# Rotary halves kept feature-major in a two-head-per-buffer attention and FFN kernel: products on whole halves, packing by DMA, contexts in two buffers

## Chip, cores, metric

One core of a Trainium2 chip runs the whole program; the metric is the device time of one launch in microseconds, setup of the weights included. The kernel before took 2349.39 us (median of three runs, 2348.72 to 2353.3).

## What is computed

Eight batches of 512 tokens x 512 features go through one adaLN transformer block: latent attention with 16 heads, then a feed-forward layer with eight low-rank experts, of which two are gated in per token. Cut to what matters:

```python
h = layernorm(x) * (1 + ca) + sa
kv_c = h @ W_kvd + b_kvd                    # 512 -> 128
q_c  = h @ W_qd + b_qd                      # 512 -> 384
k = concat([heads(kv_c @ W_ku + b_ku, 128), rope(heads(kv_c @ W_kr + b_kr, 64))])
q = concat([heads(q_c @ W_qu + b_qu, 128), rope(heads(q_c @ W_qr + b_qr, 64))])
v = heads(kv_c @ W_vu + b_vu, 128)
probs = softmax(causal(q @ k.T / sqrt(192)))
x = x + ga * ((probs @ v) @ W_o + b_o)
x = x + gb * ffn(layernorm(x) * (1 + cb) + sb)
# rope(t): t1, t2 = halves of 32; [t1*cos - t2*sin, t2*cos + t1*sin]
```

## The kernel before, in words

**Precision.** Every float32 product is made of three fp32r matmuls (`three`, L481): each operand is a HI part, rounded by ScalarE's copy, and a LO part, the rest, subtracted by VectorE (`hi_of` L869, `lo_of` L1138).

**Absorbed weights.** A prologue multiplies W_qu and W_ku of each head (`wp`, 384 x 128) and W_vu and W_o (`wvo`, 128 x 512), splits them and stores them in DRAM. A head's unrotated score is then `query(j)` (nine matmuls of 512 columns, `wp` against the query latent `qcT`) against the key latent `kvT`; a context is taken from the latent itself (`kvr`) and `project` applies `wvo`: 12 matmuls of 512 columns for each of four token tiles, summed over the four heads of a group.

**Loops.** Batches (8) over groups of heads (4, `GH` = 4 heads each). The engines each run their own program in a hand-written order; `Place` only counts semaphores. PSUM has four banks `mb` in a ring, taken by everything that `m` counts, and four banks `sk` for scores. A block on PE may start when the bank four blocks back has been read (`m_bank`, L474).

**A head on PE.** `score(j, i)` for query tile i (five matmuls each over (i+1)*128 keys: three for the latent part, two for the rotary part `q2` x `kk`), then, after VectorE's minimum and bias (L1211, L1214), ScalarE's exponential (L909), VectorE's reciprocal (L1222) and GpSimd's `normalise` (L1688), `turn(j, i)` transposes the probabilities, and `context(j)` multiplies them with the values. The scores of head j+1 run among the turns of head j.

**Rotary part before.** `rotate(g, t, k)` (PE L517, VectorE L1164, GpSimd L1675) makes, for token tile t and queries (k = 0, 260 columns, ten matmuls with the bias row; the last four columns are a shift for the softmax) or keys (k = 1, 256 columns, four matmuls), the token-major product for the four heads of a group. VectorE multiplies with cosines and sines (three products, and one for the shift), GpSimd adds twice into `rq`. `rope(j, k)` (PE L549) then transposes four tiles per head back to feature-major, and ScalarE and VectorE split it into `q2` and `kk`. The eight `rotate` blocks of group g+1 stand in heads 1 and 2 of group g, `rope` two heads ahead. `ready` (VectorE L1184) copies the group's shifts to `cb` and its bias to `qbg`; ScalarE's `query(0)` waits for it.

**Projection before.** All heads of a group write one buffer `cxT`; the four `project` blocks of group g stand in head 0 of group g+1 (those of the last group after it), before `context(0)` overwrites the buffer. `wvo` is single: SyncE loads the next 2 MB after `project(3)` (L371 to L375).

**Tail of a batch.** `project(t)` for the last group, the residual and second layernorm (`gated`, `residual_stats`, `normed` on VectorE, `residual` and `rstd_of` on GpSimd), the first two heads' `query` and `rope` of the next batch, `feature` transposes, `score(0, i)` of the next batch, then experts and base layer.

## Time and profile before

| | us |
|---|---|
| median of three runs | 2349.39 |
| profiled execution, its own time | 2347.21 |
| its span, first to last instruction | 2345.4 |
| mean granted TensorE clock | 0.979 |

The profile's page gives the busy time of each engine and the span in slices; the windows give the same for chosen stretches, so that one batch can be read stage by stage; the timeline gives single instructions by start. On PE the mean duration of a matmul is longer than the distance to the next one, as they overlap: distances between starts are used. The DMA table gives the median time from issue to landing of each kind of load.

### The profile page before, as it was taken

What the parts mean: (1) busy time and instruction counts of PE and PEld (TensorE: products, weight loads), DVE (VectorE), ACT (ScalarE), POOL (GpSimd) and SP (SyncE); (2) the same over time, 40 slices, a digit from 0 to 9 for tenths busy, and PEclk for the clock granted to TensorE, in tenths of its full rate; (3) what the DMA queues carried; (4) which work ended last, traced back from release to release, by engine and by line L of the source; (5) the groups of instructions that cost most, each with busy time, mean ns of one, the idle gap of its engine ahead of it and who ended that gap; (6) DMA issues with size and microseconds to landing.
All of it is one profiled execution on the core that took longest, in us unless ns stands there. A gap on an engine that the chain in (4) does not pass through costs nothing.

```text
span 2345.4 us, 36186 instructions
## 1 busy us (share of the span) xinstructions
PE 2199.8 (94%) x12834; PEld 1869.2 (80%) x12834; DVE 1610.3 (69%) x5019; ACT 916.6 (39%) x2286; POOL 871.5 (37%) x1174
## 2 busy tenths in 40 slices
PE   5879999999999999999999999999999999999987
PEld 1258888788878888788888888788887888788876
DVE  4348776677776776677866777777766778667763
ACT  2225443344533444244434445334442444334441
POOL 2124333344334332443433442444424434444422
PEclk8889999999999999999999999999999999999997
DMA  8961222332232221322233222332222222332222
GB/s 325 373 207 42 77 77 104 120 115 77 78 135 97 79 82 68 122 100 77 84 122 133 77 77 95 118 104 77 77 99 105 94 90 86 143 91 85 84 65 106
DMA packets 80131, 256.23 MB, mean 109 GB/s; under 512 B 10097, under 2 KB 10257, under 8 KB 77905
## 3 DMA queue, kind: packets, MB, share of 16 engines
q1 hardware_dynamic: 76368, 242.00, 29.6%
q0 software_dynamic: 3584, 11.91, 1.4%
q8 instruction: 104, 1.70, 0.3%
q14 instruction: 75, 0.61, 0.1%
HBM read 222.81 MB, written 31.08 MB: 108 GB/s over the span
## 4 chain that ended last, share of the span: by engine, by line
PE 59%; DVE 23%; ACT 10%; issue 3%; DMA 3%; POOL 1%; SPq 0%; POOLq 0%; DVEq 0%
PE mb L483 12%; PE mb L485 12%; PE mb L484 11%; DVE pT L1228 4%; PE sk L483 4%; DVE sk L1211 4%; PE sk L485 4%; PE sk L484 4%; ACT pr L909 3%; PE mb L582 3%; PE mb L555 2%; DVE nb L1214 2%; DMA acc<-in_wmod 2%; PE sk L570 2%; PE sk L571 2%
## 5 line engine op out<-in xcount | busy, mean ns | idle before, releaser
L1688 POOL TENSOR_TENSOR pr<-pr,rsm 128x128 f32<-128x128 f32 (+3 forms) x512 | 369.6, 723 | 1021.5 <-DVE rsm L1222 1019.8
L909 ACT ACTIVATE pr<-sk,nb 128x128 f32<-128x128 f32 (+3 forms) x512 | 270.3, 528 | 466.2 <-DVE nb L1214 465.9
L916 ACT ACTIVATE pT<-mb 128x128 fp32r<-128x128 f32 (+3 forms) x512 | 212.6, 435 | 150.9 <-PE mb L582 141.5
L1211 DVE CUSTOM_DVE_ANT_0 sk<-sk,cst 128x128 f32<-128x128 f32 (+3 forms) x512 | 250.4, 489 | 8.4 <-PE sk L571 6.9
L1228 DVE TENSOR_TENSOR pT<-mb,pT 128x128 fp32r<-128x128 f32 (+3 forms) x512 | 237.4, 483 | 26.5 <-ACT pT L916 23.2
L1681 POOL TENSOR_TENSOR rr<-rr 128x256 f32<-128x256 f32 x256 | 191.4, 748 | 137.4 <-DVE rr L1180 134.3
L582 PE MATMUL mb<-cst,pr 128*128 128x128 f32 x1280 | 213.3, 276 | 14.3 <-DVE q L1143 9.5
L876 ACT ACTIVATE qa<-mb,qbg 128x512 fp32r<-128x512 f32 x128 | 87.7, 685 | 344.9 <-PE mb L485 189.1
L483 PE MATMUL mb<-wvo,cxT 128*128 128x512 f32 x512 | 211.6, 413 | 6.5 <-DVE acc L1242 3.2
L485 PE MATMUL mb<-wvo,cxT 128*128 128x512 f32 x512 | 202.2, 395 | 0.0
L484 PE MATMUL mb<-wvo,cxT 128*128 128x512 f32 x512 | 202.2, 395 | 0.0
L1145 DVE SCALAR_TENSOR_TENSOR qa<-mb,qbg,qa 128x512 fp32r<-128x512 f32 x128 | 96.0, 750 | 148.0 <-ACT qa L876 147.8
L1682 POOL TENSOR_TENSOR rr<-rr 128x256 f32<-128x256 f32 x256 | 191.7, 749 | 0.0
L483 PE MATMUL sk<-kvT,qa 128*128 128x128 f32 (+3 forms) x512 | 190.7, 372 | 0.0
L582 PEld LDWEIGHTS mb<-cst,pr 128*128 128x128 f32 x1280 | 150.7, 140 | 40.6 <-DVE q L1143 14.1
L555 PE MATMUL mb<-cst,rr 128*128 128x128 f32 x1024 | 150.3, 277 | 32.0 <-POOL rr L1682 18.5
L483 PE MATMUL mb<-pT,kvr 128*128 128x512 f32 (+3 forms) x512 | 161.5, 315 | 8.7 <-DVE pT L1228 8.7
L555 PEld LDWEIGHTS mb<-cst,rr 128*128 128x128 f32 x1024 | 120.4, 142 | 60.9 <-issue 21.5
L483 PE MATMUL mb<-qcT,wp 128*128 128x512 f32 x384 | 157.8, 411 | 10.4 <-DVE kk L1143 9.0
L485 PE MATMUL sk<-kvT,qa 128*128 128x128 f32 (+3 forms) x512 | 165.9, 324 | 0.0
L484 PE MATMUL sk<-kvT,qa 128*128 128x128 f32 (+3 forms) x512 | 165.6, 323 | 0.0
L485 PE MATMUL mb<-pT,kvr 128*128 128x512 f32 (+3 forms) x512 | 165.0, 322 | 0.0
(211 smaller groups left out, 5784.1 us busy)
## 6 DMA issues: line engine op xcount, KB each, us to landing
wvo<-wvo_d SPq DMA_DIRECT2D x33, 2048.0 KB, 7.9
wp<-wp_d SPq DMA_DIRECT2D x130, 384.0 KB, 3.2
wr<-wr_d SPq DMA_DIRECT2D x33, 780.0 KB, 4.3
xn<-in_x SPq DMA_DIRECT2D x16, 1024.0 KB, 9.2
pT<-base_d SPq DMA_DIRECT2D x8, 2048.0 KB, 7.5
rr<-in_heads_w SPq DMA_DIRECT2D x16, 576.5 KB, 8.1
cxT<-ff_d SPq DMA_DIRECT2D x8, 1056.0 KB, 10.3
wvo_d<-cxT SPq DMA_DIRECT2D x16, 512.0 KB, 8.4
```

The source lines that it names most:

```text
L483: nc.tensor.matmul(o, a[HI], b[HI], start=first, stop=False, skip_group_check=True)
L484: nc.tensor.matmul(o, a[HI], b[LO], start=False, stop=False, skip_group_check=True)
L485: return nc.tensor.matmul(o, a[LO], b[HI], start=False, stop=last, skip_group_check=True)
L555: mm = nc.tensor.transpose(ps[:, t * P:(t + 1) * P], rq[:, k, t, j * P:(j + 1) * P], idf)
L582: mm = nc.tensor.transpose(ps[:, k * P:(k + 1) * P], pr[:, j % 2, o + k * P:o + (k + 1) * P], idf)
L909: nc.scalar.activation(pr[:, j % 2, o:o + w], sk[i][:, 0:w], ACT.Exp, bias=nb[:, j % 2, i:i + 1], scale=-1.0, accum_out=sm[:, j % 2, i:i + ...
L916: nc.scalar.activation(pTv[:, HI, 0:i + 1, i * P:(i + 1) * P], mb[pl.slot("m")][:, 0:w].rearrange("p (k n) -> p k n", n=P), ACT.Copy).then ...
L1211: nc.vector.tensor_tensor_reduce(ps, ps, maskt[:, S - w:S], -SCALE, 3.0e38, ALU.add, ALU.min, nmx[:, j % 2, i:i + 1]).then_inc(s_min, 1)
L1228: nc.vector.tensor_tensor(pTv[:, LO, at[0], at[1]], mb[pl.slot("m")][:, 0:w].rearrange("p (k n) -> p k n", n=P), pTv[:, HI, at[0], at[1]], ...
L1681: nc.gpsimd.tensor_tensor(o[:, :, 0, :], a, r, ALU.add)
L1682: nc.gpsimd.tensor_tensor(o[:, :, 1, :], a, r, ALU.add).then_inc(rotated, 1)
L1688: nc.gpsimd.tensor_tensor(pr[:, j % 2, o:o + w], pr[:, j % 2, o:o + w], rsm[:, j % 2, i:i + 1].broadcast_to([P, w]), ALU.mult).then_inc(p_ ...
```

## The change

It touches the rotary part, the place of the projections, and what follows from both.

- **`spin(n, kind, half)`** replaces `rotate`: weights are stationary (`wr` or `wk`, columns reordered by halves over the four heads), the latent moves with 512 columns. Queries take nine matmuls for a half, keys three. Biases are added by VectorE from a column. VectorE makes two products of a half (with cosines and with sines, 128 x 512). `spin_sum` on GpSimd subtracts and adds, `spun` on ScalarE makes the HI part, `spin_lo` on GpSimd the LO part. `rope` is gone. SyncE's `pack(n)` moves a head's 32 partitions of both halves by four transfers into `q2` and `kk`; `score(j, 0)` waits for them on `pack_in`.
- **`shift`/`shiftT`**: the shifts of all 16 heads are made once per batch, nine matmuls of 512 columns with 16 output rows, four small transposes, one copy to `cb`. `ready`, `qbg`, `cbn`, `grp_ready` are gone. The bias step L1214 becomes a `tensor_scalar`.
- **Contexts** of even groups go to `hT`, of odd ones to `cxT` (`cxs[n % 2]`).
- **Projections** of group g stand, in groups 1 and 2, one each in heads 1, 2 (two) and 3 of the next group; in the last group in heads 0 (three) and 1. `after_project` on SyncE loads the next `wvo` behind `project(3)` as before.
- **`spin`** of group g+1 stands in heads 0 and 1 of group g; for the next batch's first group, from the last head on.
- SyncE's program is written after PE's, with absolute counts (`told`).
- The prologue has three row jobs fewer; the DMA descriptor scratch size is given.

```diff
-            def rotate(g, t, k, new=False):
...
+            def spin(n, kind, half, new=False):
+
                 ps = m_bank()
...
+                cols = slice(half * HF, (half + 1) * HF)
+                if kind == QQ:
+                    if half == 0:
+                        pe.wait_ge(wr_in, 16 * (n + 1))
...
                     for m in range(NM):
...
+                        mm = three(ps[:, :], [wr[:, hl, m, cols] for hl in (HI, LO)], [qcT[:, hl, m, :] for hl in (HI, LO)], m == 0, m == NM - 1)
...
+                    o = n % NG * KW + half * HF
+                    mm = three(ps[:, :], [wk[:, hl, o:o + HF] for hl in (HI, LO)], [kvT[:, hl, :] for hl in (HI, LO)], True, True)
...
+            def shift():
+
+                ps = m_bank()
+                for m in range(NM):
+                    mm = three(ps[0:NH, :], [gsp[:, hl, m, :] for hl in (HI, LO)], [qcT[:, hl, m, :] for hl in (HI, LO)], m == 0, m == NM - 1)
...
             def score(j, i, after_y=False):
 
                 if i == 0:
                     pe.wait_ge(m_free, pl.since(("q", j % 2)))
+                    pe.wait_ge(pack_in[j % 2], 64 * (pl.at("s") // (2 * NT) + 1))
```

PE's order in a group (`n` counts groups over all batches, `h0 = 4n`); GpSimd, ScalarE and VectorE follow it:

```diff
+            def group(n, first, last, more):
...
                 turn(0, 0)
                 turn(0, 1)
                 if first:
...
                     turn(0, 2)
...
                     turn(0, 3)
-                    query(2)
+                    query(h0 + 2)
                     for i in range(NT):
                         score(1, i, after_y=True)
...
+                    spin(n + 1, KK, 0)
+                    spin(n + 1, KK, 1)
+                    spin(n + 1, QQ, 0)
+                elif not last:
                     score(1, 0)
                     score(1, 1)
+                    spin(n + 1, KK, 0)
+                    turn(0, 2)
                     score(1, 2)
+                    spin(n + 1, KK, 1)
+                    turn(0, 3)
+                    score(1, 3)
+                    query(h0 + 2)
+                    spin(n + 1, QQ, 0)
+                else:
+                    score(1, 0)
+                    score(1, 1)
+                    project(0)
                     turn(0, 2)
...
+                    score(1, 2)
+                    turn(0, 3)
+                    score(1, 3)
                     project(1)
...
+                    query(h0 + 2)
                     project(2)
...
+                context(n, 0)
...
                 score(2, 0)
                 score(2, 1)
                 if not last:
...
+                    spin(n + 1, QQ, 1)
+                else:
+                    project(3)
                 turn(1, 2)
                 score(2, 2)
...
                 turn(1, 3)
                 score(2, 3)
...
+                if not first and not last:
+                    project(0)
...
+                query(h0 + 3)
+                context(n, 1)
...
                 turn(2, 3)
                 score(3, 3)
+                if not first and not last:
+                    project(1)
                 if not last:
...
+                    query(h0 + 4)
                 elif more:
                     latent(1)
-                context(2)
+                if not first and not last:
+                    project(2)
+                context(n, 2)
...
                 if not last:
-                    query(1)
+                    query(h0 + 5)
                     turn(3, 2)
                     score(0, 0)
                     score(0, 1)
                     turn(3, 3)
-                    rope(1, 0)
                     score(0, 2)
-                    rope(1, 1)
                     score(0, 3)
+                    if not first:
+                        project(3)
...
             def batch(b, more):
...
                 for t in range(NT):
...
                     project(t)
...
                 if more:
...
+                    shift()
+                    query(NH * (b + 1))
+                    shiftT()
+                    query(NH * (b + 1) + 1)
```

SyncE, VectorE, ScalarE and GpSimd:

```diff
+            def pack(n):
+
+                k, rows = n % 2, slice(n % GH * 32, (n % GH + 1) * 32)
+                sp.wait_ge(rot_lo, 4 * (n // GH + 1))
+                if n >= 2:
+                    sp.wait_ge(s_full, NT * (n - 1))
+                for l in range(2):
+                    to = slice(64 * l, 64 * l + 64)
+                    sp.dma_start(q2[to, k, :].bitcast(F32), qr[rows, l, :, :].bitcast(F32)).then_inc(pack_in[k], 16)
+                    sp.dma_start(kk[to, k, :, :].bitcast(F32).rearrange("p l s -> p (l s)"),
+                                 kr[rows, :, :, :].bitcast(F32).rearrange("p h l s -> p h (l s)")).then_inc(pack_in[k], 16)
...
+            def group(n, first, last, more):
+                h0 = GH * n
+                if first:
+                    after_query(h0 + 2)
+                    pack(h0 + 3)
+                    batch_loads(n // NG, more)
+                else:
+                    pack(h0 + 3)
+                    after_query(h0 + 2)
+                if not last:
+                    after_spin(n + 1)
+                else:
+                    after_project(n - 1)
+                if not last or more:
+                    after_query(h0 + 3)
+                if not last:
+                    pack(h0 + 4)
+                    pack(h0 + 5)
+                    after_query(h0 + 4)
+                    after_query(h0 + 5)
+                    pack(h0 + 6)
+                    if not first:
+                        after_project(n - 1)
...
+            def spun(n, kind):
+
+                act.wait_ge(rot_sum, told["unit", kind, n])
+                for k in range(2):
+                    if n:
+                        act.wait_ge(pack_in[k], 128 * n)
+                for half in range(2):
+                    dst = qr[:, HI, half, :] if kind == QQ else kr[:, half, HI, :]
+                    nc.scalar.activation(dst, tmp[:, kind, half, :], ACT.Copy).then_inc(rot_hi, 1)
...
+                nc.vector.scalar_tensor_tensor(out=tmp[:, kind, half, :], in0=src, scalar=b, in1=cost, op0=ALU.add, op1=ALU.mult)
+                nc.vector.scalar_tensor_tensor(out=tmp[:, kind, 3 - half, :], in0=src, scalar=b, in1=sint, op0=ALU.add, op1=ALU.mult).then_inc(m_free, 1)
...
+            def spin_sum(n, kind):
+
+                pool.wait_ge(m_free, told["spin", kind, n, 1])
+                pool.wait_ge(m_free, told["spin", kind, n, 0])
+                t = tmp[:, kind, :, :]
+                nc.gpsimd.tensor_tensor(t[:, 0, :], t[:, 0, :], t[:, 2, :], ALU.subtract).then_inc(rot_sum, 1)
+                nc.gpsimd.tensor_tensor(t[:, 1, :], t[:, 1, :], t[:, 3, :], ALU.add).then_inc(rot_sum, 1)
+
+            def spin_lo(n, kind, half):
+
+                pool.wait_ge(rot_hi, told["unit", kind, n] - 1 + half)
+                dst = [qr[:, hl, half, :] if kind == QQ else kr[:, half, hl, :] for hl in (HI, LO)]
+                nc.gpsimd.tensor_tensor(dst[LO], tmp[:, kind, half, :], dst[HI], ALU.subtract).then_inc(rot_lo, 1)
...
                 normalise(1, 2)
...
+                if not last:
+                    spin_sum(n + 1, KK)
                 normalise(1, 3)
...
+                    spin_lo(n + 1, KK, 0)
+                    spin_lo(n + 1, KK, 1)
+                normalise(2, 2)
+                if not last:
+                    spin_sum(n + 1, QQ)
+                normalise(2, 3)
...
+                    spin_lo(n + 1, QQ, 0)
+                    spin_lo(n + 1, QQ, 1)
                 normalise(3, 0)
```

## Rows read from the trace of the kernel before

**Rows 1.** The page: busy us, share of the span, instructions of each engine.

```profile
PE 2199.8 (94%) x12834; PEld 1869.2 (80%) x12834; DVE 1610.3 (69%) x5019; ACT 916.6 (39%) x2286; POOL 871.5 (37%) x1174
```

**Rows 2.** Windows of one batch: length, busy us (instructions) per engine, PEclk, DMA share, GB/s.

```profile
995.30:1040.70 45.40, 44.27 (x292) 39.73 (x290) 36.91 (x122) 23.10 (x61) 24.28 (x33) 1.00 0.40 134
769.60:825.80 56.20, 55.34 (x342) 48.95 (x342) 40.64 (x131) 24.27 (x64) 22.52 (x32) 1.00 0.24 81
825.80:882.00 56.20, 55.32 (x342) 48.91 (x342) 40.63 (x131) 24.27 (x64) 22.51 (x32) 1.00 0.24 81
882.00:939.00 57.00, 54.72 (x307) 46.17 (x306) 38.57 (x111) 26.44 (x64) 12.98 (x17) 1.00 0.20 70
939.00:956.60 17.60, 17.60 (x105) 15.31 (x104) 13.85 (x37) 0.60 (x1) 12.67 (x16) 1.00 0.39 143
956.60:995.30 38.70, 33.72 (x194) 28.03 (x193) 24.78 (x85) 11.85 (x25) 11.36 (x15) 1.00 0.30 114
```

**Rows 3.** Timeline, PE, in a middle group: start, us, engine, line, op, out<-in.

```profile
805.67 0.28 PE L483 MATMUL mb<-wr,qcT 128*128 128x260 f32 x1
...
806.88 0.49 PE L582 MATMUL mb<-cst,pr 128*128 128x128 f32 x3
...
808.09 0.28 PE L483 MATMUL mb<-wk,kvT 128*128 128x256 f32 x1
...
808.57 0.60 PE L582 MATMUL mb<-cst,pr 128*128 128x128 f32 x4
```

**Rows 4.** The same near the end of that group; in brackets idle before it.

```profile
812.49 1.07 PE L555 MATMUL mb<-cst,rr 128*128 128x128 f32 x8
813.32 0.48 PE L483 MATMUL mb<-pT,kvr 128*128 128x512 f32 x1
...
815.45 0.33 PE L582 MATMUL mb<-cst,pr 128*128 128x128 f32 x1
816.17 0.44 PE L582 MATMUL mb<-cst,pr 128*128 128x128 f32 x2 [0.40 <-DVE q L1143]
816.99 0.47 PE L483 MATMUL mb<-qcT,wp 128*128 128x512 f32 x1 [0.38 <-DVE kk L1143]
```

**Rows 5.** Groups by line and shape, VectorE and GpSimd: busy us, mean ns, idle before.

```profile
L1214 DVE SCALAR_TENSOR_TENSOR nb<-nmx,cb 128x1 f32<-128x1 f32 x512 | 134.4, 262 | 18.0
...
L1145 DVE SCALAR_TENSOR_TENSOR qa<-mb,qbg,qa 128x512 fp32r<-128x512 f32 x128 | 96.0, 750 | 148.0 <-ACT qa L876 147.8
...
L1284 DVE TENSOR_SCALAR ve<-mv 128x1 f32<-128x1 f32 x32 | 4.9, 153 | 1.1
...
L1702 POOL TENSOR_TENSOR acc<-acc,xn 128x512 f32<-128x512 f32 x32 | 42.4, 1325 | 29.7 <-DVE acc L1275 29.7
```

**Rows 6.** Timeline, PE, in the tail of a batch.

```profile
956.57 0.39 PE L483 MATMUL mb<-qcT,wp 128*128 128x512 f32 x1
...
958.44 0.40 PE L485 MATMUL mb<-qcT,wp 128*128 128x512 f32 x1
960.50 1.06 PE L555 MATMUL mb<-cst,rr 128*128 128x128 f32 x8 [1.66 <-POOL rr L1682]
...
965.76 0.66 PE L555 MATMUL mb<-cst,rr 128*128 128x128 f32 x4 [1.59 <-DVE q L1143]
967.15 1.95 PE L491 MATMUL mb<-cst,xn 128*128 128x128 f32 x12 [0.74 <-DVE kk L1143]
```

**Rows 7.** DMA issues: count, KB each, median us from issue to landing.

```profile
wvo<-wvo_d SPq DMA_DIRECT2D x33, 2048.0 KB, 7.9
...
wvo_d<-cxT SPq DMA_DIRECT2D x16, 512.0 KB, 8.4
...
out_y<-xn SPq DMA_DIRECT2D x32, 256.0 KB, 2.0
```

**Rows 8.** Timeline, PE, at the end of the prologue.

```profile
172.26 3.65 PE L555 MATMUL mb<-cst,rr 128*128 128x128 f32 x16 [6.88 <-POOL rr L1682]
```

**Rows 9.** Window behind it; columns as in rows 2.

```profile
172.00:178.00 6.00, 5.74 (x30) 5.64 (x31) 3.47 (x8) 2.57 (x5) 0.12 (x1) 0.60 0.31 118
```

More of the change, by code:

```diff
@@ L31 @@
 HI, LO = 0, 1
+QQ, KK = 0, 1
 class Place:
@@ L48 @@
         "kv_row": dict(m=1),
-        "rotate": dict(m=1, ab=1),
-        "group": dict(grp=1),
+        "spin": dict(m=1),
+        "shift": dict(m=1),
+        "shiftT": dict(m=1),
         "query": dict(m=1, hi=1, qm=1),
-        "rope": dict(m=1, hi=1),
         "score": dict(s=1),
@@ L669, in _ @@
                 score(0, i)
-            def group(g, first, last, more):
+            def group(n, first, last, more):
+                h0 = GH * n
                 turn(0, 0)
@@ L744, in group @@
                 score(3, 1)
-                if not last:
-                    rotate(g + 1, 3, 0)
-                elif more:
+                if last and more:
                     latent(0)
@@ L965, in _, with group @@
                 latent(m)
-            pl.done("kv_row", "kv_row", "group")
+            pl.done("kv_row", "kv_row")
             query(0)
             query(1)
-            pl.done(*["rotate"] * (2 * NT))
-            for j in range(2):
-                rope(j, 0)
-                rope(j, 1)
+            pl.done("shift", "spin", "spin", "shiftT", "spin", "spin")
+            spun(0, KK)
+            spun(0, QQ)
             for i in range(NT):
                 score(0, i)
-            def group(first, last, more):
+            def group(n, first, last, more):
+                h0 = GH * n
                 turn(0)
@@ L1044, in group @@
                 turn(1)
+                if not last:
+                    spun(n + 1, QQ)
                 score(3, 0)
                 score(3, 1)
-                if not last:
-                    pl.done("rotate")
-                elif more:
+                if last and more:
                     latent(0)
                 turn(2)
+                turn(3)
                 score(3, 2)
+                score(3, 3)
+                if not first and not last:
+                    pl.done("project")
                 if not last:
-                    pl.done("rotate", "group")
-                turn(3)
-                score(3, 3)
-                if not last:
-                    query(0)
-                    rope(0, 0)
-                    rope(0, 1)
+                    query(h0 + 4)
                 elif more:
                     latent(1)
-                context(2)
+                if not first and not last:
+                    pl.done("project")
+                context(n, 2)
                 turn(0)
@@ L1450, in _, with group @@
             reciprocal(0, NT - 1)
-            def group(g, first, last, more, x_loads=0):
+            def group(n, first, last, more, x_loads=0):
+                h0 = GH * n
                 turn(0)
@@ L1735, in _, with group @@
                 pool.dma_start(gate_d[:, k, :], gab[0:B, k, :]).then_inc(gate_out, 16)
-            for k in range(ROWS, NJ):
-                store(k)
-            pl.done("kv_row", "kv_row", "query", "query")
-            for t in range(NT):
-                rotate(t, 0)
-                rotate(t, 1)
-            pl.done("group", *["rope"] * 4)
+            for kind in (KK, QQ):
+                spin_sum(0, kind)
+                for half in range(2):
+                    spin_lo(0, kind, half)
             for i in range(NT):
                 normalise(0, i)
-            def group(first, last, more):
-                pl.done("turn", "turn")
-                if first:
-                    pl.done("rope", "turn", "rope", "turn", "query", "rope", "rope", "context", "query")
-                else:
-                    pl.done("project", "turn", "rope", "project", "rope", "project", "turn", "rope", "query", "rope",
-                            "project", "query", "context")
+            def group(n, last, more):
                 normalise(1, 0)
@@ L1845, in batch @@
                     pl.done("ffn_out")
-                pl.done(*["step"] * (2 * NT + 2 * more), "batch")
+                pl.done("batch")
             for b in range(B - 1):
```

1017 lines of the change are left out of this document (415 added, 602 removed).

## Prediction

> **What bounds the kernel now.** I read the page's first block [rows 1]: PE is busy for 94% of the span, VectorE for under 70%. Then one batch stage by stage [rows 2]; the six windows are group 0, group 1, group 2, group 3 (the last), the stretch to the end of the last `project`, and the feed-forward tail, 271.1 us together. PE works for 55.3 of 56.2 us in a middle group at a granted clock of 1.00. So in the groups TensorE's instruction stream is the time, and a matmul removed is time won unless something else comes due. PE idles for 10.2 us in a batch (window less PE busy, summed), 5.0 of them in the tail.
>
> A matmul's mean duration overlaps its neighbours', so I price by starts. A rotary block for queries (`rotate` k=0, ten matmuls of 260 columns) takes 806.88 - 805.67 = 1.21 us, one for keys 808.57 - 808.09 = 0.48 us [rows 3], that is 0.12 us for one matmul of some 256 columns. Eight `rope` transposes take 813.32 - 812.49 = 0.83 us, 0.104 us each, the switch back to matmuls in it [rows 4]. Nine spacings of 512 columns are read from a query: 958.44 - 956.57 over eight, 0.234 us each [rows 6].
>
> **Removed and added on PE, per group.** Out go 4 x (1.21 + 0.48) = 6.76 us of `rotate` and 32 rope transposes x 0.104 = 3.33 us (4 heads x 2 x 4 in the code; 32 groups): 10.1 us. In come four `spin` blocks, 18 + 6 = 24 matmuls of 512 columns x 0.234 = 5.6 us. Net 4.5 us x 32 = 143 us. `shift` adds 9 x 0.234 = 2.1 us and four tiny transposes, put at 0.2 us: 2.3 x 8 batches = 18 us. Content: **-125 us**. `project`, `query`, `score`, `turn`, `context` keep their instructions.
>
> **The other engines** aren't the bound. VectorE loses its small products (eight blocks of about 1 us in a group) and eight rope corrections of 0.7 us, 13.5 us, and gains eight products of at most 0.75 us (L1145 [rows 5]): 6 us. The bias step L1214 takes 262 ns on average for one column, a `tensor_scalar` of that size, L1284, 153 ns [rows 5]: 16 x 0.11 us more off per group. From 40.6 us busy in 56.2 it falls to about 31 in 50. ScalarE swaps eight rope copies for four. GpSimd drops sixteen adds of 256 columns and gets eight of 512 at about 1.3 us (L1702, two SBUF inputs like these [rows 5]), 10.4 us against some 12.
>
> **Waits that go.** In groups 0 to 2 the turns of the last head start late: the first at 815.45, the next at 816.17 after a wait for VectorE's rope correction (q), and the following query at 816.99 after kk [rows 4]. Three transposes need 0.3 us and take 1.54. In front of it VectorE has `ready` and two rope corrections in a row; both are deleted. With what ScalarE loses waiting for `qbg`, I count 1.5 us in each of three groups, 0.6 in group 0's opening and 1.2 in the last group. In the tail PE waits 1.66 us for GpSimd's last rotary add and 1.59 us for q [rows 6]. There the new order puts `shift` and `query` before VectorE's statistics of tile 3: after the last project 4.2 us of matmuls, ScalarE 0.7, VectorE 0.75, statistics 1.1, rstd 0.7, `normed` 0.6 is about 8 us, against 10.6 now (956.57 to 967.15 [rows 6]), but then `score` waits for the first pack (below), so 1.7 us remain. Together 4.5 + 0.6 + 1.2 + 1.7 = 8 us x 8 = **-64 us**. That is most of the 10.2 us of idle, the least sure term; it may be zero.
>
> **A wait that comes: the output weights.** Before, `wvo` is loaded after `project(3)` in head 0 and next used a group later. Now, in group 2, `project(3)` stands at the end of the fourth head, and only then may `after_project` load group 2's weights. The last group uses them at once: `project(0)` is its sixth block. Between lie `context(3)` (three matmuls each of 512, 384, 256 and 128 columns, 3 x (0.23 + 0.18 + 0.12 + 0.12) = 2.0 us), three transposes 0.3, and scores of 128 and 256 columns, ten matmuls x 0.12 = 1.2: 3.4 to 3.5 us. The 2 MB load lands 7.9 us after issue [rows 7], and 0.2 us go by before the issue; the pack just ahead of it in SP's queue may still be on the wires. 8.1 + 0.5 - 3.4 = 5.2 us of PE standing still, once a batch: **+42 us** (bounds 3.5 and 7 us: 28 to 56). Behind that wait on PE stand turn(0,2), whose loss makes ScalarE and VectorE idle too, so nothing fills it. Other loads have time: `wp` and `wr` are issued a head or more ahead, groups 1 and 2 reach their first project only in head 1 of the group, more than 15 us after the load.
>
> **The clock.** In the prologue a wait of 6.88 us [rows 8] is followed by a granted clock of 0.60 in the next 6 us [rows 9], a mix of the full level and 1.2 GHz. A 5 us hole per batch may do the same. From nothing to 3 us; I take 1.5 x 8 = **+12 us**.
>
> **The rotary chain and its packs.** Halves now go PE, VectorE (1.4 us), GpSimd sum (2.6), ScalarE (1.2), GpSimd low part (2.6), then SP packs a head by four transfers, 768 KB from SBUF to SBUF. No row shows such a transfer. The nearest: `out_y` 256 KB in 2.0 us, `wvo_d` 512 KB in 8.4, both out of SBUF [rows 7]; with four issues of some 0.35 us it is 3.4 to 9.8 us, and I take 5, nearer to the short one since the long one ran beside a full prologue. The low part is done about 4 us after turn(2,1). In group 0 the PE blocks from there to `score(0,0)` sum to 10.5 us, which leaves 6.5 for the pack; in groups 1 and 2 two projects of 2.8 more leave 12. So a wait of 0 to 3.3 us in group 0; I take 0.5 x 8 = **+4 us**. In the prologue everything is exposed: `spin` ends some 5 us later than `rotate` did with the GpSimd chain of 10.4 us serial behind it and a pack of 5, while now PE restarts at 172.26 [rows 8]: about 5 us later, and the longer hole may hold the clock down: **+6 us** (2 to 15). GpSimd's in-order queue puts `spin_sum` in front of normalise(1,3) and (2,3): each has over 3 us to spare by the block sums. SP's `pack` waits stand ahead of `after_query`; the loads behind them are due a head later.
>
> One rule of the Trainium skill speaks against the packs: *SBUF — State Buffer*, section "Door 1: The DMA port swizzle", says that DMA bandwidth goes with how many of the 16 ports the partitions reach, and 32 neighbouring partitions, which are all that a pack reads, reach half of them. At half of the 436 GB/s that the page gives, 768 KB are 3.5 us of wire, an estimate, and with issue and fixed time the pack would be nearer 7 than 5 us; no row here shows it.
>
> **Sum.** 2345.4 - 125 - 64 + 42 + 12 + 4 + 6 = 2220.4 us of span. The profiled execution took 2347.2, 1.8 more than its span: 2222.2. The median of the runs shown, 2349.4, is 2.2 above the profiled one: **2224.5 us**.
>
> **Rivals.**
> (a) *The `wvo` wait doesn't appear* (the load lands in under 4 us, or its hole is made good by later waits): -54 us, **2170**. For it: later waits of the last group may be absorbed. Against: 7.9 us over 33 loads.
> (b) *The short heads bind.* In group 0, heads 2 and 3 shrink to 8.3 us of PE, against VectorE's 36.9 us in that group [rows 2] less the 13.5, which is 5.9 us for one head, with the halves' 6 us to fit in somewhere; in-order queues then keep PE waiting as now. None of the 64 us comes: **2289**.
> (c) *Packs are late* at the long end, 9.8 us: 3.3 x 8 in group 0, 4 x 7 in the tail, 4 in the prologue, less the 4 counted: 54 us more, **2279**.
> (d) *Slower than before.* The same mechanism in every group: `score(0,0)` waits for `pack_in` on PE's in-order queue with all turns behind it. It needs to give back 125 us, 3.9 in each of 32 groups, so a pack would have to land 12 + 3.9 = 16 us after the low part in the middle groups, twice the slowest row of its size. Then **2355** or more.
>
> **How the numbers follow.** Forecast 0.58 (its own range 2190 to 2260), (a) 0.12, (b) 0.17, (c) 0.09, (d) 0.04. The range takes in (b) and (c) and leaves out (a) and (d): 2178 to 2292. The measurement can tell some 0.2%, 5 us. All cases but (d) are faster by more; with a little for the space between, faster 0.95, same 0.01, slower 0.04.
>
> **What would show it.** PE: 24 matmuls of 512 columns per group under `spin`, no `rope`, middle groups of about 50 us and group 0 of 39. In the last group a wait of 4 to 6 us before `project(0)`, released by the DMA of `wvo`; no such row refutes that term. A row "PE score waited for DMA q or kk" once in a batch or less supports the packs at 5 us; in every group it is (c) or (d). PE's waits for VectorE under 3 us a batch show the 64 us; over 8 is (b). Half-clock windows behind the `wvo` hole show the clock term. It would be wrong above all if waits that I don't see replace those that go, since 64 of the 125 us net rest on them.

## Result and the profile after

The changed kernel takes **2280.94 us** (median of four runs, 2279.68 to 2282.09) against 2349.05 for the kernel before in the same series: ratio 0.971, 95% interval 0.970 to 0.972, or 68 us faster. Forecast were 2224.5 us and a gain of 125, so the direction is right and a good half of the gain is there; the time lies in the whole range (2178 to 2292), but not in the forecast's own (2190 to 2260). The profiled execution took 2280.99 us with a span of 2279.2, 58.8 us above the 2220.4 of the sum.

The page, busy us and share of the span (before: [rows 1]):

```profile
PE 2070.8 (91%) x10860; PEld 1720.1 (75%) x10860; DVE 1395.0 (61%) x4057; ACT 853.0 (37%) x2155; POOL 835.6 (37%) x909
```

PE lost 129 us of busy time and its share fell from 94 to 91%: it now stands idle more. The windows of one batch, with the columns and the stages of [rows 2]:

```profile
713.50:755.30 41.80, 39.96 (x230) 34.35 (x229) 31.02 (x96) 21.13 (x58) 23.53 (x27) 1.00 0.78 207
755.30:805.10 49.80, 49.80 (x279) 43.34 (x278) 33.55 (x101) 22.68 (x62) 23.07 (x26) 1.00 0.49 120
805.10:854.90 49.80, 49.80 (x279) 43.33 (x277) 33.46 (x100) 22.18 (x60) 21.45 (x25) 1.00 0.58 153
854.90:918.80 63.90, 55.15 (x290) 46.52 (x289) 36.50 (x100) 24.15 (x58) 10.19 (x14) 0.92 0.35 110
918.80:934.20 15.40, 15.40 (x74) 12.54 (x73) 12.39 (x24) 2.91 (x5) 11.54 (x9) 1.00 0.50 187
934.20:976.50 42.30, 36.24 (x188) 30.05 (x187) 22.05 (x75) 9.81 (x21) 12.81 (x14) 0.92 0.55 151
```

The two middle groups fell from 56.2 to 49.8 us, and PE is busy in all of it. Group 0 gave only 3.6 us. The last group got *longer*, 57.0 to 63.9, at a granted clock of 0.92, and so did the tail, 38.7 to 42.3 (it now holds `shift`, 2.3 us; in the stretch ahead `spin` has taken the place of `rotate`, and it is 2.2 us shorter). PE's waits, summed over the run (engine, line, waited for: us, times, longest):

```profile
PE mb L309 <- DMA wvo<-wvo_d: 58.3, 8, 7.9
...
PE sk L309 <- issue: 22.0, 6, 3.7
PE sk L309 <- DMA kk<-rr: 16.0, 1, 16.0
```

The first is project(0) of the last group, once a batch. The second is `score(0,0)` in the tail and the third the same block at the end of the prologue; both wait for the first pack. (The view names no releaser for the second; in e4 below the pack starts earlier, and this wait is gone.) The timeline of PE around the first (start, us, in brackets idle before it):

```profile
856.28 0.28 PE L405 MATMUL sk<-kk,q 128*128 128x256 f32 x1
863.91 0.77 PE L309 MATMUL mb<-wvo,hT 128*128 128x512 f32 x1 [7.35 <-DMA wvo<-wvo_d]
...
868.70 0.40 PE L311 MATMUL mb<-wvo,hT 128*128 128x512 f32 x1
868.93 0.49 PE L416 MATMUL mb<-cst,pr 128*128 128x128 f32 x3
```

This wait, called the hole from here on, is 7.35 us, and the twelve matmuls behind it take 868.93 - 863.91 = 5.02 us instead of 2.8. Two windows chosen by the clock, one around each wait's end:

```profile
858.40:868.60 10.20, 4.69 (x11) 3.77 (x12) 1.71 (x6) 0.84 (x4) 0.40 (x1) 0.50 0.37 139
947.30:954.10 6.80, 6.40 (x24) 6.06 (x25) 3.60 (x13) 2.70 (x7) 0.72 (x2) 0.51 0.96 255
```

Both stand at half clock, 1.2 GHz. In the kernel before, the prologue and the last batch's tail left out, four of the eight batches had one half-clock stretch of 3.4 us and the others none. SyncE's queue ahead of the hole shows what the load had in front of it:

```profile
850.50 0.54 SPq L750 DMA_DIRECT2D q<-rr  x1
851.09 0.60 SPq L751 DMA_DIRECT2D kk<-rr  x1
851.73 0.60 SPq L750 DMA_DIRECT2D q<-rr  x1
852.38 1.05 SPq L751 DMA_DIRECT2D kk<-rr  x1
853.47 0.59 SPq L718 DMA_DIRECT2D wvo<-wvo_d  x1
```

A pack costs SyncE 2.9 us of issuing, and the load behind it lands at 863.9. The DMA table of this one load, and then that of the next, which the last group issues at 885.7 with no pack near it:

```profile
wvo<-wvo_d SPq DMA_DIRECT2D x1, 2048.0 KB, 10.3
```

```profile
wvo<-wvo_d SPq DMA_DIRECT2D x1, 2048.0 KB, 7.8
```

It is so in every batch: the eight loads behind group 2's pack land in 9.8 to 10.5 us (median 10.3), the eight without a pack in 7.7 to 9.0 (median 7.9). Over the run (issues, KB, median us to landing; `wvo` before: [rows 7]):

```profile
wvo<-wvo_d SPq DMA_DIRECT2D x32, 2048.0 KB, 10.4
kk<-rr SPq DMA_DIRECT2D x256, 256.0 KB, 4.6
...
q<-rr SPq DMA_DIRECT2D x256, 128.0 KB, 3.6
```

The tail, timeline of GpSimd, SyncE and PE, one fence each:

```profile
937.99 1.46 POOL L1664 TENSOR_TENSOR acc<-acc,xn 128x512 f32<-128x512 f32 x1
...
939.91 1.28 POOL L1645 TENSOR_TENSOR rr<-rr 128x512 fp32r<-128x512 f32 x1
```

```profile
941.23 0.54 SPq L750 DMA_DIRECT2D q<-rr  x1
...
943.10 0.97 SPq L751 DMA_DIRECT2D kk<-rr  x1
```

```profile
942.62 1.53 PE L317 MATMUL mb<-cst,xn 128*128 128x128 f32 x12 [0.82 <-DVE xn L1262]
947.70 0.45 PE L309 MATMUL sk<-kvT,qa 128*128 128x128 f32 x1 [3.56 <-issue]
```

GpSimd's last low part stands behind residual sum 3, so the first pack starts at 941.2 and PE gets it at 947.7, 6.5 us later. The score blocks behind the wait last with four transposes among them, from 947.70 to 954.26, 6.6 us. In group 0, at full clock, four score blocks take 3.2 and four transposes 0.35.

### The profile page after: what moved, and what is told of

It is laid out like the page before. It is cut to its first block, busy times and chain, and to the rows that moved or that the text cites. A ratio compares the mean times of both kernels' runs of the same rounds, so it can differ in the third digit from the quotient of the medians.

```text
span 2279.2 us, 31352 instructions
## 1 busy us (share of the span) xinstructions
PE 2070.8 (91%) x10860; PEld 1720.1 (75%) x10860; DVE 1395.0 (61%) x4057; ACT 853.0 (37%) x2155; POOL 835.6 (37%) x909
## 4 chain that ended last, share of the span: by engine, by line
PE 68%; DVE 10%; DMA 7%; ACT 7%; POOL 6%; issue 2%; SPq 1%; POOLq 0%; DVEq 0%; ACTq 0%
PE mb L309 14%; PE mb L311 14%; PE mb L310 14%; PE mb L416 5%; PE sk L309 5%; PE sk L311 4%; PE sk L310 4%; DMA wvo<-wvo_d 4%; PE sk L404 3%; PE sk L405 3%; DMA acc<-in_wmod 2%; ACT pr L904 2%; DVE pT L1201 2%; POOL rr L1645 2%; POOL acc L1664 2%
## 5 line engine op out<-in xcount | busy, mean ns | idle before, releaser
L911 ACT ACTIVATE pT<-mb 128x128 fp32r<-128x128 f32 (+3 forms) x512 | 204.9, 435 | 124.1 <-PE mb L416 116.9
L309 PE MATMUL sk<-kvT,qa 128*128 128x128 f32 (+3 forms) x512 | 198.6, 388 | 47.7 <-issue 22.0
L416 PE MATMUL mb<-cst,pr 128*128 128x128 f32 x1280 | 205.3, 276 | 5.2 <-DVE cxT L1128 2.6
L1130 DVE SCALAR_TENSOR_TENSOR qa<-mb,qbias,qa 128x512 fp32r<-128x512 f32 x128 | 96.0, 750 | 146.8 <-ACT qa L866 146.8
L1645 POOL TENSOR_TENSOR rr<-rr 128x512 fp32r<-128x512 f32 x128 | 167.1, 1322 | 23.5 <-ACT rr L899 23.5
L311 PE MATMUL sk<-kvT,qa 128*128 128x128 f32 (+3 forms) x512 | 170.4, 333 | 0.0
L310 PE MATMUL sk<-kvT,qa 128*128 128x128 f32 (+3 forms) x512 | 170.1, 332 | 0.0
L404 PE MATMUL sk<-kk,q 128*128 128x128 f32 (+3 forms) x512 | 169.3, 331 | 0.0
L405 PE MATMUL sk<-kk,q 128*128 128x128 f32 (+3 forms) x512 | 168.9, 330 | 0.0
L309 PE MATMUL mb<-pT,kvr 128*128 128x512 f32 (+3 forms) x512 | 159.5, 311 | 8.4 <-DVE pT L1201 8.4
L1215 DVE TENSOR_TENSOR acc<-mb,acc 128x512 f32<-128x512 f32 x128 | 88.0, 687 | 127.9 <-PE mb L311 127.6
L311 PE MATMUL mb<-pT,kvr 128*128 128x512 f32 (+3 forms) x512 | 165.3, 323 | 0.0
L310 PE MATMUL mb<-pT,kvr 128*128 128x512 f32 (+3 forms) x512 | 165.1, 322 | 0.0
L309 PE MATMUL mb<-wvo,hT 128*128 128x512 f32 x256 | 109.6, 428 | 58.3 <-DMA wvo<-wvo_d 58.3
L309 PE MATMUL mb<-qcT,wp 128*128 128x512 f32 x384 | 156.1, 406 | 3.9 <-DVE qa L1130 3.9
L311 PE MATMUL mb<-qcT,wp 128*128 128x512 f32 x384 | 152.1, 396 | 0.0
L310 PE MATMUL mb<-qcT,wp 128*128 128x512 f32 x384 | 152.0, 396 | 0.0
## 6 DMA issues: line engine op xcount, KB each, us to landing
wvo<-wvo_d SPq DMA_DIRECT2D x32, 2048.0 KB, 10.4
```

Source lines behind the costliest of these rows:

```text
L309: nc.tensor.matmul(o, a[HI], b[HI], start=first, stop=False, skip_group_check=True)
L310: nc.tensor.matmul(o, a[HI], b[LO], start=False, stop=False, skip_group_check=True)
L311: return nc.tensor.matmul(o, a[LO], b[HI], start=False, stop=last, skip_group_check=True)
L404: nc.tensor.matmul(ps, q2[:, j % 2, q], kk[:, j % 2, HI, 0:w], start=False, stop=False, skip_group_check=True)
L405: nc.tensor.matmul(ps, q2[:, j % 2, q], kk[:, j % 2, LO, 0:w], start=False, stop=True, skip_group_check=True).then_inc(s_full, 1)
L416: mm = nc.tensor.transpose(ps[:, k * P:(k + 1) * P], pr[:, j % 2, o + k * P:o + (k + 1) * P], idf)
```

## Experiments

Medians of four runs (the last of five); the ratio is to the kernel before, with its 95% interval. The stages are PE's, in us, each the median over six batches of the profiled execution, from the last matmul of a stage to the last of the next; g0 to g2 are groups 0 to 2, "last" is group 3, "end" is everything behind it. There were five series: the changed kernel, e1 to e4, e5 to e8, e9 to e11, and e12. The kernel before was run again in each, with medians of 2347.6 to 2351.8 us; a difference of some 2 us between rows of different series means nothing, and there the ratios are the safer guide.

| kernel | us | ratio (interval) | g0 | g1 | g2 | last | end |
|---|---|---|---|---|---|---|---|
| before | 2349.1 | | 45.7 | 56.2 | 56.2 | 57.0 | 56.8 |
| changed | 2280.9 | 0.971 (0.970 to 0.972) | 41.7 | 49.8 | 49.8 | 63.9 | 57.5 |
| e1 | 2254.3 | 0.959 (0.957 to 0.961) | 41.7 | 49.8 | 49.8 | 61.7 | 56.3 |
| e2 | 2257.5 | 0.960 (0.958 to 0.962) | 41.7 | 49.8 | 49.8 | 61.5 | 56.8 |
| e3 | 2276.7 | 0.969 (0.967 to 0.971) | 41.7 | 49.8 | 49.8 | 64.6 | 56.7 |
| e4 | 2254.7 | 0.959 (0.957 to 0.961) | 41.7 | 49.8 | 49.8 | 63.2 | 54.8 |
| e5 | 2248.5 | 0.956 (0.955 to 0.958) | 41.7 | 52.5 | 52.6 | 56.2 | 56.3 |
| e6 | 2215.0 | 0.943 (0.941 to 0.944) | 41.7 | 49.8 | 49.8 | 55.6 | 56.4 |
| e7 | 2197.9 | 0.935 (0.934 to 0.937) | 41.7 | 49.8 | 49.8 | 55.5 | 55.7 |
| e8 | 2247.2 | 0.956 (0.954 to 0.957) | 41.7 | 52.6 | 53.8 | 55.9 | 55.1 |
| e9 | 2255.7 | 0.960 (0.959 to 0.962) | 41.7 | 49.8 | 49.8 | 63.3 | 54.7 |
| e10 | 2188.6 | 0.931 (0.929 to 0.932) | 41.7 | 49.8 | 50.5 | 54.1 | 55.3 |
| e11 | 2209.2 | 0.940 (0.937 to 0.943) | 41.7 | 49.8 | 49.8 | 59.3 | 54.9 |
| e12 | 2173.1 | 0.927 (0.925 to 0.928) | 41.7 | 49.8 | 50.5 | 54.1 | 53.2 |

**e1: the last group's projections later.** On PE, ScalarE and VectorE alike:

```diff
 # last group, head 0
-  score(1, 1); project(0); turn(0, 2); score(1, 2); turn(0, 3); score(1, 3); project(1); query(h0 + 2); project(2)
+  score(1, 1); turn(0, 2); score(1, 2); turn(0, 3); score(1, 3); query(h0 + 2)
 # head 1
-  project(3); turn(1, 2); score(2, 2); turn(1, 3); score(2, 3)
+  project(0); project(1); turn(1, 2); score(2, 2); project(2); turn(1, 3); score(2, 3); project(3)
```

> Last group only: project(0) and project(1) move from the first head to the second head, behind scores (2,0) and (2,1), project(2) and (3) follow there; nothing else changes. Theory A (the missing gain is the wait for wvo and the half clock behind it): between the load's issue and project(0) PE now has about 11 us of work instead of 3.4, the 7.3 us wait falls under 1 us, the half-clock window of 10.2 us goes, and the first project takes 2.8 instead of 5.0 us: -(7.3 + 2.2) x 8 = -76 us, about 2205. Rival B (heads without extra matmuls are bound by VectorE and ScalarE, as in group 0, where 2.9 us of PE waits stand in three short heads): the first head of the last group becomes short and gives back 1 us or more per batch, and the crowded second head more: 2215 to 2240, with turn or context waits on VectorE in the first head.

The wait for `wvo` is gone from PE's list, yet only 26.6 of 76 us came. The waits of 846 to 870 us, and VectorE's timeline there:

```profile
PE sk L309 <- DVE qa L1133: 3.8, 1, 3.8
...
PE mb L309 <- DVE pT L1204: 2.1, 1, 2.1
```

```profile
854.80 1.27 DVE L1228 BATCH_NORM_STATS2 stats<-xn 128x6 f32<-128x512 f32 x2
...
858.74 2.64 DVE L1242 TENSOR_SCALAR xn<-xn,mv,rstd 128x512 f32<-128x512 f32 x4
861.30 0.74 DVE L1133 SCALAR_TENSOR_TENSOR qa<-mb,qbias,qa 128x512 fp32r<-128x512 f32 x1
```

The layernorm work for the next rows stands in that head. `context(0)` waits 2.1 us for `pT`, and `score(2,0)` 3.8 us for `qa`, which VectorE makes right behind the normalising. PE still fell to half clock (856.2 to 866.4). Rival B's mechanism holds: taking the hole's wait away uncovers VectorE. At 2254 us it cost more than the 2215 to 2240 that B allowed.

**e2: the hole filled.** This kernel does extra work that the result doesn't need (arguments cut):

```diff
+ if t == 0 and pl.at("pg") % NG == NG - 2:
+     for _ in range(30):
+         nc.tensor.matmul(ps, kvr[:, HI, 0, :], qcT[:, HI, 0, :], start=True, stop=True)
  if t == 0:
      pe.wait_ge(wvo_in, ...)
```

> Adds work that is no part of the result: 30 matmuls of 512 columns into project(0)'s own bank of the last group, before its wait for wvo (8 times); project(0) then overwrites them. They need 30 x 0.234 = 7.0 us and fit into the hole of 7.3 us. Theory A (the clock falls because PE idles in the hole, and this costs about 2.2 us in project(0) of 5.0 instead of 2.8 us): the hole keeps its length, the half-clock window behind it goes, -2.2 x 8 = -18 us, about 2263. Rival: the slow project(0) has another cause (weights that have only just landed, traffic of the load), then it still takes 5 us and the time stays at 2281.

```profile
849.14 6.97 PE L439 MATMUL mb<-qcT,kvr 128*128 128x512 f32 x30
856.36 0.50 PE L309 MATMUL mb<-wvo,hT 128*128 128x512 f32 x1 [0.24 <-DMA wvo<-wvo_d]
```

The hole is as long as before (7.2 us from 849.14), project(0) takes 2.87 us, and the kernel with 240 more matmuls is 23.5 us *faster*. The rival, that the load slows project(0), falls. The clock behind the hole is a cost of its own.

**e3: the load ahead of the pack.** In SyncE's queue, groups 1 and 2: `after_project(n - 1)` before `pack(h0 + 6)`.

> In groups 1 and 2 SP's queue has the wvo load before the pack of head 6 instead of behind it. Theory A (the load lands 10.4 us after its issue instead of the 7.9 of the kernel before because a pack of 768 KB, issued in the 3 us ahead, is on the wires): landing of this load back near 8 us, issue 0.4 us sooner, the wait 7.3 to about 4.5 us: -2.8 x 8 = -22 us, about 2259. Rival: the pack isn't what slows it; landing stays near 10 us, the change is under 4 us. The pack, now behind the load, must land before the scores of the last group's third head, over 20 us later, and costs nothing in either theory.

```profile
wvo<-wvo_d SPq DMA_DIRECT2D x1, 2048.0 KB, 8.9
```

PE's wait for the load went from 58.3 to 50.3 us in all. The time fell by 4.3 us, and the two intervals overlap. Theory A was wrong in the size, but the run doesn't clear the pack: its four transfers are now issued 0.5 to 2.5 us behind the load (848.4 to 850.4 for a load at 847.92), so load and pack are under way together as before. The eight loads of group 2 land in 8.9 to 9.9 us here, against 9.8 to 10.5 with the pack ahead. In e5, where the load of group 2 has no pack near it, they land in a median of 8.1 us, and in e10, where a pack comes 6 us behind it, in 7.9. So the traces put the 2.4 us beyond 7.9 down to the pack's company, and not to its place in the queue. This is read from loads of several orders; no run took the pack away and left the rest.

**e4: low parts first in the tail.** On GpSimd:

```diff
-  if more:
-      spin_lo(n0 + NG, (QQ, QQ, KK, KK)[t], t % 2)
+  if more and t < 2:
+      for half in range(2):
+          spin_lo(n0 + NG, (QQ, KK)[t], half)
```

> In the tail GpSimd makes the four low parts of the rotary halves two at a time behind the residual sums 0 and 1, instead of one behind each of the four sums. Theory A (the first pack starts 6 us after it could, because the last low part stands behind residual sum 3): the pack starts some 3 to 4 us earlier than now (941.2), score(0,0) no longer waits 3.6 us, and most of the half clock behind it (3.0 us in the four scores) goes; against it residual 3 comes up to 1.3 us later: -(3.6 + 2 - 1.3) x 7 = -30 us, about 2251. Rival: the chain of statistics for tile 3 is the bound, and the wait only moves from the pack to the features: 2275 to 2290.

-26.3 us; the first pack starts 3.2 us behind the end of the projections instead of 7.0, and `score(0,0)` doesn't wait. A new wait appears ahead of `shiftT`, for VectorE's `shift`, which stands behind the statistics of tile 2:

```profile
PE mb L377 <- DVE pr L1162: 22.9, 7, 3.3
```

The wait moved forward, and what was gained is its shrinking and the clock.

**e5: all projections in head 0 again, the rotary part kept.** In groups 1 and 2 project(0) to (3) go back among head 0's blocks and `after_project` behind them.

> Undoes one part: groups 1 and 2 project in their first head again, as the kernel before did, and wvo is loaded right behind the last of these; the rotary part of the change stays. Theory A (the wvo wait comes from spreading the projections): wait and half clock go, -76 us, but heads 1 to 3 of two groups become short and wait for VectorE as group 0's do, 2.9 us a group, +46: about 2250. If short heads cost nothing, 2205. Rival C (the spread carries the gain of the change, since it feeds PE in the short heads): over 2281, with PE waits of over 5 us in each middle group.

2248.5 for 2250. Windows of groups 1 and 2:

```profile
745.10:797.60 52.50, 50.68 (x278) 43.17 (x277) 33.87 (x100) 22.10 (x61) 21.31 (x24) 1.00 0.54 146
797.60:850.20 52.60, 50.79 (x278) 43.26 (x278) 33.87 (x100) 22.17 (x61) 21.34 (x24) 1.00 0.54 145
```

With the same PE work the groups are 2.7 us longer each: the heads without projections wait as group 0's do, for the same outputs of VectorE and 1.9 us in sum. The last group is 7.7 us shorter. So the change without the spread, that is the rotary part with `shift` and the two context buffers, is worth 101 us; spreading the projections gains 5.4 us a batch in the middle groups and loses about 9 in the last group and the end.

**e6 and e7: the statistics moved too.** e6 is e1 with `row_stats`, `row_vars`, the normalising and `rstd_of` in heads 1 to 3 of group 2; e7 adds e4's tail, and the prologue's sums and low parts on VectorE.

> As e1_projects_later, and VectorE's statistics and normalising of the next rows (2.5 us of statistics, 0.6 behind them, 2.6 us of normalising), with GpSimd's rstd, move from the first head of the last group into heads 1 to 3 of group 2. Theory B' (in e1 the hole was no longer than its cover: 8.2 us of PE time were lost in that head to VectorE's queue and the half clock, because this work stood there and used the wvo hole before): the waits of that head fall to about 1 us, -7.2 x 7 = -50 us against e1, about 2203, and the half-clock window goes. Rival: it is the load after all (landing 11 us after its issue), then project(0) waits for wvo where turn (1,0) did and the time stays within 15 us of e1's 2254.

> e6 plus the tail of e4_tail_low_parts_first, and in the prologue the sums and low parts of the first rotary halves on VectorE (0.7 us each) instead of GpSimd (1.3 us). If the three act in different places they add: 2203 - 26 - 5 = about 2172, with the prologue wait of 16 us at about 11. If they share one bound (VectorE), the sum falls short by 10 us or more.

The last group falls from 61.7 to 55.6 us, and group 2 pays nothing for its new work. e6 gives 39.3 of the 50 us expected: B' holds, a fifth smaller than put. e7 is 17.1 us below e6 where 31 were hoped for. The prologue's wait did go from 16.0 to 12.0 us; the tail gave 0.7 us a batch instead of 2.7. Of these 2.7, 1.1 had already come with e6, whose end stage is 56.4 against 57.5, and the half clock behind its wait for `shift` lasts 6.8 us in four of the seven batches, where e4 shows 3.4.

**e8: e5 with early statistics and e4's tail.**

> e5 plus the early statistics of e6 plus the tail of e4. Theory A: 2250 - 26, and up to 1 us a batch more where VectorE is freer in the last group: about 2220. Where the last group's first head is bound by VectorE in e5 as in e1, the early statistics give up to 50 us: 2175.

A miss: 2247 against 2220. Group 2 grew by 1.2 us, since VectorE binds its short heads already (PE's waits for `qa` in scores went from 16.4 to 21.1 us over the run, those for `hT` from 5.8 to 12.8), the last group didn't need the relief, and only the end fell, by 1.2. In the third batch of e5 the last group takes 57.7 us at a clock of 0.94, in the second 54.7, with no wait over 0.6 us in either ahead of it; why the clock falls in some batches only is open, and so is a part of e8's miss.

**e9: the tail's wait filled.** As e2, with 15 matmuls into the bank of `score(0,0)` before its wait for the pack.

> Adds work that is no part of the result: 15 matmuls of 512 columns into the bank of score(0,0), before its wait for the first pack in the tail (7 times; 15 x 0.234 = 3.5 us, the wait is 3.6 us); score(0,0) then overwrites them. Theory A: the four scores behind the wait take 6.6 us instead of 3.5 because of the half clock that the idle of PE brought on; with the wait filled it goes: -3 x 7 = -21 us, about 2260. Rival: the clock had fallen already in the waits ahead of it (0.5, 0.8 and 0.8 us for VectorE), or the fill only lengthens the block: within 5 us of 2281.

-25.3 us. The four scores and the feature between them take 3.66 us instead of 6.56.

**e10 and e11: project(3) earlier in group 2.** In its fourth head, for PE in e10:

```diff
   turn(3, 0); turn(3, 1)
+  if n % NG == NG - 2: project(3)
   query(h0 + 5)
   ...
   score(0, 3)
-  if not first: project(3)
+  if not first and n % NG != NG - 2: project(3)
```

with SyncE's `after_project` moved to fit, and the last group's project(0) behind score(1,2); e11 has project(3) behind score(0,1). Both have e4's tail and e7's prologue.

> Instead of moving the last group's projections (e6, e7), group 2's project(3) moves to the front of its fourth head, behind turn(3,1), and the wvo load behind it: 8 us earlier; the last group's project(0) goes one step back, behind score(1,2). Tail and prologue as in e7, the row statistics stay in the last group. Theory A (what counts is PE work between the load and its first use, about 12 us here against a landing of 10.4): no wvo wait, last group 54.7 us as in e5; the fourth head of group 2 loses its cover before context(3), 0.6 to 1 us, as in group 0. Per batch 0.8 less than e7 and a tenth more or less: about 2190. Rival B (VectorE's statistics in the last group's first head wait and bind as in e1): 4 us or more a batch over e7, over 2225.

> As e10, but project(3) stands behind score(0,1) of that head: the load starts about 4 us earlier than in the changed kernel, so PE has 8 us of work before project(0) against a landing of 10.4. Theory A: a wvo wait of 2 to 3 us a batch with little half clock (+1), and no loss in group 2: 1.5 to 3 us a batch over e10, 2200 to 2212. If e11 is the faster one, the loss of cover in group 2's fourth head is larger than the wait it removes.

2188.6 for 2190 and 2209.2 for 2200 to 2212. No `wvo` wait in e10, the last group at 54.1 us with the statistics still in it, and 0.7 us lost in group 2, as said. Rival B falls for this order: the waits of e1 don't come; project(0) to (2) stand in that head again, and the matmuls cover VectorE's statistics. The load is issued 8.4 us ahead of the end of group 2 instead of 1.4, and used 11.1 us after its issue. It also lands in 7.9 us and not in the 10.4 that theory A reckoned with, as the pack is now 6 us behind it. The hole of 7.4 us is gone, and its clock with it. In e11, with a pack 2.5 us behind, the load lands in 9.2 us, PE waits 1.7 to 3.3 us ahead of project(0), and the clock falls in five of the eight batches.

**e12: shift first.** On e10, VectorE takes `shift()` behind `gated(3)`.

> On e10: in the tail VectorE takes shift from the bank right behind the last gating product, where it stands idle for 1.2 us for GpSimd's residual sum, instead of behind the statistics of tile 2. That removes the 3.3 us for which PE waits ahead of shiftT (22.9 us in seven batches). Theory A (another wait stands behind it: the features need the normalised rows of tile 3, which VectorE finishes only some 0.8 us sooner): PE's wait moves to the first feature, 0.8 x 7 = 6 us gained, about 2183. Rival (the wait was a bound of its own): -3.3 x 7 = -23 us, about 2165. Third: a longer unbroken wait ahead of the features brings the half clock back: 2190 or more.

```profile
902.41 1.53 PE L317 MATMUL mb<-cst,xn 128*128 128x128 f32 x12 [2.94 <-DVE xn L1282]
```

PE's wait of 3.3 us ahead of `shiftT` became one of 2.9 ahead of the features, as theory A has it, but the gain is 15.5 us between the medians, about 10 by the ratios, and not 6: the end fell by 2.1 us a batch. The window around it, e10 and then e12:

```profile
901.00:914.00 13.00, 9.79 (x57) 8.73 (x58) 8.51 (x20) 6.08 (x10) 3.63 (x5) 0.87 0.90 221
```

```profile
895.00:909.00 14.00, 10.43 (x65) 8.63 (x64) 10.40 (x24) 6.89 (x12) 5.38 (x6) 1.00 0.93 251
```

The half clock of the tail is gone in six of the seven batches: behind one wait of 2.9 us the clock stayed up, behind e10's wait of 3.3 it fell. The third theory is refuted. e12 is the best version: ratio 0.927 to before, 4.7% faster than the changed kernel (2173.1 / 2280.9), with nothing computed differently.

## Why the prediction was right and wrong

**The number.** 2280.9 us is in the whole range only because that takes in rivals (b) and (c), and it lies within 2 us of (c)'s 2279. That nearness is luck: of (c) only the term of the tail came, of (b) only group 0, and the largest part of the miss is a clock that no rival had.

**Content, -125 us: right.** PE has 10860 matmuls for 12834. Content -4.5 us and 1.5 us of waits gave 50.2 us for a middle group; it is 49.8, with no wait left in it.

**Waits that go, -64 us: over-sized.** Middle groups gave 1.9 us each beyond their content. Group 0 was put at 39.6 us by the terms (45.7 - 4.5 - 2.1 + 0.5) and takes 41.7. No pack is late in it; by its window PE idles 41.80 - 39.96 = 1.8 us, and in [rows 2] it idled 45.40 - 44.27 = 1.1. So I took 2.1 us of waits out of a stage that had 1.1 by my own row, and none of it went: rival (b) holds in group 0, 2.1 x 8 = **17 us**. The row alone wouldn't have told: a middle group idled 0.9 us by it and gave 1.9. e5 shows it is a matter of heads without other matmuls: take the projections out of a middle group's later heads, and it is 2.7 us longer.

**wvo wait, +42 us: right in place and cause, too short.** 58.3 us, just above the upper bound of 56. The other terms of the sum came as put: PE had 3.5 us of work, and the load was issued 0.5 us behind project(3). The step that failed is the company of the pack, which was named and given 0.5 us. The load lands in 10.3 us with the pack ahead of it, and in 7.9, the very figure of [rows 7], where none is near: 2.4 us. **16 us**.

**Clock, +12 us: the term that failed most.** I priced 1.5 us behind one hole and nothing in the tail. By the timeline the matmuls behind the hole took 2.2 us too long and those behind the tail's wait 6.6 - 3.5 = 3.0: 2.2 x 8 + 3.0 x 7 = 39 us, **27 more** than counted. The runs that held the clock and left the waits give even more, 23.5 and 25.3 us. By the table most of the other 10 lies in the stage that wasn't touched: with the hole filled the end fell by 0.7 us a batch too, and with the tail's wait filled the last group by 0.6. Why the clock behind one wait gets better when the other is filled is open. In [rows 8, 9] there stood a wait of 6.9 us followed by a clock of 0.60; nearly twice the duration for the matmuls behind the hole could have been read from that.

**Tail: -1.7 us of waits, wrong.** I let `score(0,0)` wait for a pack of 5 us and took it as covered. It starts after residual sum 3 in GpSimd's order, which the code shows, and takes 6.5 us. PE idles 42.30 - 36.24 = 6.1 us in the tail, where it idled 5.0 [rows 2]. This is (c)'s term of the tail: it had 4 us a batch, and the wait is 3.6 us in seven batches, with a pack of 6.5 us and not of 9.8, since the pack also starts late. Of the signs given for the packs, "once in a batch or less" came, and yet a pack doesn't take 5 us.

The Trainium skill, *SBUF — State Buffer*, section "Door 1: The DMA port swizzle", says that DMA bandwidth goes with the number of ports that the partitions reach; the estimate made with its figure was nearer to 7 than to 5 us. The runs agree with the length: 6.5 us here, and 7.05 in the prologue, from SyncE's first issue to PE's score (timelines of SyncE and PE):

```profile
169.69 0.66 SPq L750 DMA_DIRECT2D q<-rr  x1
```

```profile
176.74 0.45 PE L309 MATMUL sk<-kvT,qa 128*128 128x128 f32 x1 [15.99 <-DMA kk<-rr]
```

No run varied the partitions, so the cause isn't shown.

**Group 0's packs, +4: none seen. Prologue, +6: as put, within what one profile can tell.** Group 0 of the first batch ends 1.9 us later (228.4 for 226.5), though it is 4.0 us shorter: 5.9 us. In the other profiles with the same prologue that end lies between 226.3 and 229.6.

**VectorE's bias step** was to fall from 262 to about 153 ns:

```profile
L1187 DVE TENSOR_SCALAR nb<-nmx,cb 128x1 f32<-128x1 f32 x512 | 139.9, 273 | 18.5
```

It takes 273. L1284 [rows 5] adds one constant, this one reads two columns; whether that is the reason no run tells. VectorE is at 33.5 us in a middle group, not 31, and it costs nothing there, since PE never waits.

By stages: the terms gave the last group and the end together 113.8 - 4.5 - 1.2 + 5.2 + 1.5 + 2.3 - 1.7 = 115.4 us, and they take 121.4. Of these 6.0 us a batch 2.1 are the hole and 3.7 the clock. That leaves 0.2 for the tail's waits, though PE's idle time there is 2.8 us above what the terms gave (1.1 more for 1.7 less), so the split into terms isn't exact here; some of it is counted twice or made good elsewhere. With 2.1 for group 0 and -0.8 for the middle groups it is 7.3 a batch, some 58 us in eight, against 58.8 measured. Rival (a) is refuted by the wait's row, (d) and (c)'s term for group 0 by the missing pack waits in the groups. That a part of the change could turn out a loss (the spread, e5) was in none of my cases.

## To carry over

A hole on the bounding engine costs its length and can then cost the clock behind it: price the work that follows at both clock levels. Here the waits of 7.35, 3.6 and 3.3 us had half clock behind them, the one of 2.9 us in e12 mostly had none, and in one batch of e5 the clock fell with no wait over 0.6 us ahead of it. When a single-buffered weight is reloaded, count the matmuls between its last use and its next in the new order; here issuing it 7 us earlier, which also took it away from a pack, shortened the last group by 9.8 us a batch, where spreading the projections had gained 5.4. Take a landing time from loads with the same company: 7.9 us became 10.3 beside a pack. Before filling or closing a hole, read which other engine uses it: in e1 VectorE's statistics did.

## What the runs showed of the hardware

Adding 240 matmuls to a kernel made it 23.5 us faster (e2), and 105 made it 25.3 us faster (e9): in the tail the clock weighs as much as the wait itself (3.6 us in seven batches), at the hole less than half as much (58.3 us). And packs between SBUF tiles are slow. The windows of the `wvo` hole, and of the prologue's wait, in which only two packs run:

```profile
858.00:863.50 5.50, 0.00 (x0) 0.00 (x0) 2.11 (x7) 1.02 (x4) 0.40 (x1) 0.54 0.74 278
169.70:176.70 7.00, 0.00 (x0) 0.00 (x0) 0.00 (x0) 0.00 (x0) 0.00 (x0) 0.50 0.77 152
```

At the same share of busy DMA engines (0.74 and 0.77) the load moves 278 GB/s and the packs 152. The two differ in source, in partitions and in size, and no run separates these. A pack's four transfers hold SyncE's queue for 0.54 to 1.05 us each in the fence above, and up to 1.8 us elsewhere in the run, where the `cxT` load at 934.38 takes 0.32; but a `wp` load takes up to 2.1 us too, so kind alone doesn't set it.
